# Three rounds of bracketing instead of four, the first shared by all partitions, and the eigenvectors computed beside layer 0

## The chip, the cores and the metric

The kernel runs on one core of a Trainium2 chip. The metric is the device time of one execution in microseconds. Inside the core five engines run their own instruction lists and meet at semaphores: TensorE (PE), VectorE (DVE), ScalarE (ACT), GpSimd (POOL) and SyncE (SP).

## What is computed

Four graph networks follow one another on x (128 graphs, 128 nodes, 128 features), each behind a layer norm and added back to x. Layer 0 has two mixings and ten LSTM steps, layer 1 works in the eigenbasis of a 128 by 128 Laplacian, layers 2 and 3 are two graph convolutions. What matters here:

```python
def _lstm_last(Wih, Whh, bih, bhh, xs):
    def step(carry, x_t):
        g = x_t @ Wih.T + h @ Whh.T + bias
        i, f, gg, o = jnp.split(g, 4, axis=-1)
        c = jax.nn.sigmoid(f) * c + jax.nn.sigmoid(i) * jnp.tanh(gg)
        h = jax.nn.sigmoid(o) * jnp.tanh(c)
# layer 0
h = relu(einsum('ts,bsh->bth', adj, x @ Wg0 + bg0))
h = relu(einsum('ts,bsh->bth', adj, h @ Wg1 + bg1))
for p in range(1, MAX_SKIP + 1):      # windows of 1, 2, 3 and 4 nodes
    last = _lstm_last(Wih[p - 1], Whh[p - 1], bih[p - 1], bhh[p - 1], wins)
    h = h.at[:, idx, :].set(last.reshape(Bv, nw, Hd))
# layer 1: U does not depend on x
_, U = jnp.linalg.eigh(L_norm)
agg = jnp.einsum('mn,bnd->bmd', U.T, features)
h = jax.nn.relu(agg @ W1 + b1)
return jnp.einsum('nm,bmd->bnd', U, h @ W2 + b2)
```

## The kernel before

The program goes through stages that end in a barrier of all engines: graph constants, `reduction_stage` (the Laplacian is made tridiagonal), `bands_stage` (its two diagonals are spread over all partitions), `layer0_stage`, `vectors_stage`, and layers 1, 2 and 3.

`layer0_stage` holds x in SBUF and takes it in eight iterations of two streams (s = 0 and 1) of eight graphs each. One iteration has 11 steps, the list `lstm`: (1,0,0) and (1,0,1) for window 1, then (p, j, 0) for p = 2, 3, 4 and j below p. At each step, for each stream, PE computes three or four gate tiles in PSUM, ACT applies sigmoid or tanh to each, DVE combines them into the cell (`cell_of`), ACT takes tanh of the cell, and DVE writes the new state (`state_of`), which PE needs for that stream's next step. While DVE waits, PE works for the other stream. Beside the steps go the front tiles of the next iteration (mixing and linear layers) and, in the steps (1,0,0) and (1,0,1), four transposes "back" for each stream and half, added to x by DVE (L1389). The order on each engine is the order in which the code is written.

The eigenvalue search runs on DVE between `cell_of` and `state_of`. Partition k looks for eigenvalue k. A round puts 32 points (`GRID`) into the partition's bracket and runs the Sturm recurrence for all of them over the 64 rows of each half of the matrix, both halves side by side: 64 calls of `advance`, three instructions of 128x64 each (L599, L600, L613), in four chunks of 16. A chunk begins with an instruction of 1024 elements (L594) and ends in `rescale` (seven instructions, L622 to L632). POOL turns a chunk into signs (L545), DVE compares neighbours and counts (`compare`, L557 and L563, 1024 elements each). At the end of a round `join_halves` (nine instructions, L641 to L650) and `end_round` (L658 to L668, with a reduction of 1024 elements) narrow the bracket 33 times, and `begin_round` starts the next. Four rounds take two iterations each. The tables `search_beside` and `compare_beside` say how many calls stand at each step and stream:

```python
search_beside = (
    dict(zip(lstm, ((0, 1), (1, 0), (1, 1), (3, 3), (1, 1), (2, 2), (3, 3), (1, 1), (1, 1), (2, 2), (1, 1)))),
    dict(zip(lstm, ((0, 1), (1, 0), (2, 2), (4, 4), (1, 1), (3, 3), (3, 3), (1, 1), (1, 1), (0, 0), (0, 0)))),
)
compare_beside = ({lstm[7]: 0}, {lstm[1]: 1, lstm[6]: 2, lstm[9]: 3})
```

`vectors_stage` then has the core to itself. DVE computes all 128 eigenvectors, one in each partition: a recurrence in eight spans of 16 rows (L772 to L782), the spans' joining (L786 to L823), pivots (L824 to L826), the twist and the factors (L830 to L856), five scans (L859), the norm with one POOL instruction, and the signs (L880 to L901). PE transposes the result (L740), multiplies it by the reduction's basis (L742, L743), and DVE copies both products out (L904 to L907).

## Time and profile before

| | us |
|---|---|
| median of 3 runs | 2171.93 (2171.27 to 2171.97) |
| profiled execution, its own time | 2169.31 |
| its span, first to last instruction | 2167.6 |
| layer 0's eight iterations (452.6 to 1238.3) | 785.7 |
| last instruction of layer 0 to first of layer 1 on DVE | 45.8 |

The span is what the trace shows; the execution's own time has 1.7 us around it. The profiled execution is 2.6 us below the median. Views of the trace give starts in us from the span's start. The idle time that a row shows in brackets stands before its first instruction, and behind the arrow is the instruction whose semaphore ended it. The granted clock of PE is 1.00 at 2.4 GHz and 0.50 at 1.2 GHz.

### The profile page before, as it was taken

Reading aid. Unit: us, or ns where it says so; the run is one execution under the profiler, and the core shown is the slowest. Engines: PE = TensorE matmul, PEld = TensorE weight load, DVE = VectorE, ACT = ScalarE, POOL = GpSimd, SP = SyncE. Lnnn points to the kernel's source line nnn. Section 1 sums busy time; section 2 is a strip of 40 time slices with the busy share of each in tenths; the row PEclk is TensorE's granted clock in tenths of the full one; section 3 lists DMA queues with packets and bytes.
Section 4 is the critical chain, followed back from the end, with each engine's and each line's share of the span. In section 5 each row is a group of like instructions: output and inputs, shape, how many; then the busy total and the mean of one; then the engine's idle time right before and its main releaser. Section 6 shows DMA issues by size and latency. Waiting matters only on the chain. (4 is left out here: it accounts for less than half of the span.)

```text
span 2167.6 us, 28046 instructions
## 1 busy us (share of the span) xinstructions
PE 1852.9 (85%) x7903; PEld 1275.8 (59%) x7903; DVE 1345.1 (62%) x5400; ACT 1276.4 (59%) x3263; POOL 361.5 (17%) x934
## 2 busy tenths in 40 slices
PE   4777777499899998999999709889687999999999
PEld 3556566457474756566674506556335676676676
DVE  5888888767877887778778776666472122121121
ACT  4666666476666666675656417787664544444542
POOL 3444444310200111110001012122000000000000
PEclk9999999999999999999999959999798999999999
DMA  5000000000000000000000000010140000000000
GB/s 205 1 1 1 1 1 1 1 1 1 1 1 0 1 0 1 1 1 1 1 1 1 1 7 39 40 40 20 52 143 1 20 20 16 15 20 11 20 20 20
DMA packets 14201, 39.42 MB, mean 18 GB/s; under 512 B 2784, under 2 KB 5216, under 8 KB 13664
## 3 DMA queue, kind: packets, MB, share of 16 engines
q1 hardware_dynamic: 14048, 37.65, 4.8%
q8 instruction: 64, 1.05, 0.2%
q14 instruction: 89, 0.73, 0.1%
HBM read 20.86 MB, written 16.78 MB: 17 GB/s over the span
## 5 line engine op out<-in xcount | busy, mean ns | idle before, releaser
L1333 ACT ACTIVATE layer_gates<-layer_bank,layer_weights_gate_bias 128x256 f32<-128x256 f32 (+2 forms) x624 | 333.5, 560 | 165.6 <-PE layer_bank L1276 154.6
L1276 PE MATMUL layer_bank<-layer_state,layer_weights_w_hh 128*128 128x256 f32 (+2 forms) x768 | 272.4, 436 | 0.0
L2044 PE MATMUL layer_bank<-layer_mixed,layer_w 128*128 128x512 f32 x512 | 223.5, 592 | 0.0
L1017 ACT ACTIVATE layer_normed<-network_x,layer_norm_shift,layer_norm_scale 128x128 f32<-128x128 f32 x400 | 164.7, 481 | 86.8 <-DVE layer_norm_shift L1009 86.8
L1274 PE MATMUL layer_bank<-layer_nodes_by_two,layer_weights_w_ih 128*128 128x512 f32 x416 | 200.9, 604 | 17.0 <-DVE layer_nodes_by_two L1414 17.0
L1003 POOL TENSOR_TENSOR layer_norm_scale<-layer_norm_variance,constant_neg_half 128x8 f32<-128x8 f32 x50 | 88.1, 1762 | 621.8 <-DVE layer_norm_variance L998 621.8
L1276 PEld LDWEIGHTS layer_bank<-layer_state,layer_weights_w_hh 128*128 128x128 f32 x768 | 145.3, 189 | 67.3 <-issue 30.6
L2044 PEld LDWEIGHTS layer_bank<-layer_mixed,layer_w 128*128 128x128 f32 x512 | 95.5, 190 | 111.4 <-issue 111.4
L545 POOL TENSOR_SCALAR multisection_signs<-multisection_polynomials 128x1088 f32<-128x1088 f32 x16 | 62.7, 3920 | 575.9 <-DVE multisection_polynomials L600 575.9
L1274 PE MATMUL layer_bank<-layer_nodes_by_four,layer_weights_w_ih 128*128 128x256 f32 x480 | 143.4, 393 | 16.9 <-DVE layer_nodes_by_four L1437 16.2
L320 PE MATMUL reduction_ps_av_rows<-graph_lap,reflectors_columns 128*128 128x127 f32 (+62 forms) x252 | 87.0, 442 | 78.0 <-DVE reflectors_columns L384 78.0
L2161 DVE COPY layer_last<-layer_bank 128x512 f32<-128x512 f32 x32 | 22.1, 690 | 210.6 <-PE layer_bank L2055 210.6
L1339 ACT ACTIVATE layer_cell_tanh<-layer_cell 128x256 f32<-128x256 f32 (+2 forms) x176 | 89.9, 511 | 99.2 <-DVE layer_cell L1396 77.6
L2106 ACT ACTIVATE layer_hidden<-layer_bank 128x512 f32<-128x512 f32 x128 | 75.5, 595 | 119.8 <-PE layer_bank L2044 119.8
L2148 DVE TENSOR_TENSOR network_x<-network_x,layer_back_bank 128x512 f32<-128x512 f32 x32 | 21.3, 686 | 197.0 <-PE layer_back_bank L2000 197.0
L1274 PE MATMUL layer_bank<-layer_nodes_by_three,layer_weights_w_ih 128*128 128x336 f32 x352 | 128.5, 460 | 5.3 <-DVE layer_nodes_by_three L1421 3.7
L1274 PEld LDWEIGHTS layer_bank<-layer_nodes_by_two,layer_weights_w_ih 128*128 128x128 f32 x416 | 75.7, 193 | 94.2 <-issue 72.4
L320 PEld LDWEIGHTS reduction_ps_av_rows<-graph_lap,reflectors_columns 128*128 128x128 f32 x252 | 63.2, 311 | 102.0 <-DVE reflectors_columns L384 102.0
L2055 PEld LDWEIGHTS layer_bank<-layer_w,layer_hidden 128*128 128x128 f32 x1024 | 116.9, 192 | 4.3 <-issue 4.3
L2055 PE MATMUL layer_bank<-layer_w,layer_hidden 128*128 128x128 f32 x1024 | 118.1, 275 | 0.0
L315 PE MATMUL reduction_ps_x<-reduction_spread 128*128 128x128 f32 (+62 forms) x252 | 87.2, 443 | 26.1 <-DVE reduction_spread L372 8.4
L1274 PEld LDWEIGHTS layer_bank<-layer_nodes_by_four,layer_weights_w_ih 128*128 128x128 f32 x480 | 89.8, 196 | 31.7 <-DVE layer_nodes_by_four L1437 17.9
(371 smaller groups left out, 3957.1 us busy)
## 6 DMA issues: line engine op xcount, KB each, us to landing
x_kept<-network_x SPq DMA_DIRECT2D x16, 512.0 KB, 2.6
network_x<-x_kept SPq DMA_DIRECT2D x16, 512.0 KB, 3.6
result<-network_x SPq DMA_DIRECT2D x32, 256.0 KB, 2.0
layer_weights_w_ih<-in_w_ihT SPq DMA_DIRECT2D x1, 1024.0 KB, 24.3
layer_weights_w_hh<-in_w_hhT SPq DMA_DIRECT2D x1, 1024.0 KB, 25.7
layer_w<-in_l_w SPq DMA_DIRECT2D x1, 512.0 KB, 4.0
layer_w<-in_l_w SPq DMA_DIRECT2D x1, 256.0 KB, 4.0
layer_weights_wg<-in_wg SPq DMA_DIRECT2D x2, 64.0 KB, 24.7
```

What stands on the lines that cost most here:

```text
L315: MM(ps_x[:, 0:1 + n], spread[:, first:first + 1].to_broadcast([P, P]), spread[:, first:1 + P], start=True, stop=True).then_inc(spread_rea ...
L320: MM(av_rows[:, 0:n], v.to_broadcast([P, P]), lap[:, first:], start=True, stop=True).then_inc(product_ready, 1)
L545: self.nc.gpsimd.tensor_scalar(self.sign[:], self.poly[:, q % 2, 1:CHUNK + 2, :], 0.0, 0.5, ALU.is_ge, ALU.subtract).then_inc(self.signs_r ...
L1003: self.rooted[s].done(self.nc.gpsimd.tensor_tensor(self.scale[s][:], self.variance[s][:], self.c["neg_half"][:], ALU.pow), "root")
L1017: ins = self.nc.scalar.activation(out[:, b, :], x[:, b, :], ACT.Relu, bias=self.shift[s][:, b:b + 1], scale=self.scale[s][:, b:b + 1])
L1274: mm = MM(out, w_ih[:, p - 1, q * P:(q + 1) * P], x, start=True, stop=(j == 0))
L1276: mm = MM(out, w_hh[:, p - 1, q * P:(q + 1) * P], state[s][:, 0:columns_of(p)], start=False, stop=True)
L1333: activated[s].done(A(gate[s][:, q, 0:n], gate_bank(s, step, q)[:, 0:n], ACT.Tanh if q == 2 else ACT.Sigmoid, bias=bias[:, k:k + 1]), (i, ...
L1339: activated[s].done(A(tanh[s][:, 0:n], cell[s][:, 0:n], ACT.Tanh), (i, "tanh", *step))
L2044: mm = MM(to[:], w2[:, k, m * P:(m + 1) * P], T2[s][:, k, :, :], start=(k == 0), stop=(k == 1))
L2055: mm = MM(to[:, b * P:(b + 1) * P], R[s][:, m, b, :], w3[:, m, :], start=(m == 0), stop=(m == 3))
L2106: activated[s].done(A(R[s][:, m, :, :], as_graphs(tile(s, ("lin2", h, m))[:]), ACT.Relu), ("relu2", h, m))
```

## The change

**The first round.** `ROUNDS` is 3, and `FIRST_GRID` is 16. In the first round all partitions search together: partition k takes 16 points of its own, at (16k + 1 .. 16k + 16) spacings, of a grid of 2048 over the whole interval. So each elementwise instruction has half the width (128x32 for 128x64, 512 elements for 1024). `sum_first` compares the counts with all 128 eigenvalue numbers (one instruction of 2048 elements) and sums over the points (one reduction of 2048 elements to 128); PE multiplies the result by a column of ones into the free front bank (`tally`), which sums over the partitions; `end_first` reads it. Rounds 2 and 3 are as before. Search memory is one tile, `multisection_memory`, with the same pieces in it.

**The eigenvectors.** The instructions of `vectors_stage` on DVE are cut into 31 pieces in a class `Vectors`, in the same order, and stand between `cell_of` and `state_of` in the last two iterations of layer 0, where the fourth round was. Their tiles lie in the memory of the search. Its 16 constants are set by POOL once round 3 is over. What is left, transpose, two products and three copies, is `basis_stage`, behind layer 0.

```diff
-ROUNDS = 4
+FIRST_GRID = 16
+ROUNDS = 3
...
+    def sum_first(self, dve):
+        V, g = self.nc.vector, FIRST_GRID
+        self.link(dve, 0, V.tensor_tensor(
+            self.at_most, self.ends[:, 3, 0:g].unsqueeze(1).to_broadcast([P, P, g]),
+            self.numbers[:].unsqueeze(2).to_broadcast([P, P, g]), ALU.is_le))
+        V.tensor_reduce(self.points_below[:], self.at_most, AX_X, ALU.add).then_inc(self.below_ready, 1)
+    def tally(self, pe, out, ones):
+        pe.wait_ge(self.below_ready, 1)
+        self.nc.tensor.matmul(out, self.points_below[:], ones, start=True, stop=True).then_inc(self.tally_ready, 1)
+    def end_first(self, dve, tally):
+        V = self.nc.vector
+        dve.wait_ge(self.tally_ready, 1)
+        V.tensor_tensor(self.T.start[:], tally, self.T.spacing[:], ALU.mult).then_inc(self.tally_taken, 1)
+        dve.wait_ge(self.tally_taken, 1)
+        self.link(dve, 0, V.tensor_scalar(self.T.spacing[:], self.T.spacing[:], 1.0 / (GRID + 1), None, ALU.mult))
...
+                        if (i, step, s) == (1, lstm[-1], 0):
+                            wait_for_reader(pe, 0, fronts[fronts.index((1, "back", 0)) - 1])
+                            search.tally(pe, front_bank[0][:, 0:1], c["ones"][:, 0:1])
+                        if (i, step, s) == (2, lstm[0], 0):
+                            pe.wait_ge(search.tally_taken, 1)
...
+            first_search_beside = (
+                dict(zip(lstm, ((0, 2), (1, 1), (1, 1), (3, 3), (1, 2), (2, 3), (3, 3), (2, 2), (2, 2), (2, 2), (2, 2)))),
+                dict(zip(lstm, ((0, 1), (1, 1), (2, 2), (4, 4), (1, 1), (3, 2), (0, 0), (0, 0), (0, 0), (0, 0), (0, 0)))),
+            )
...
+            first_compare_beside = ({lstm[6]: 0, lstm[9]: 1}, {lstm[4]: 2, lstm[6]: 3})
+            vectors_beside = (
+                dict(zip(lstm, ((0, 0), (0, 1), (1, 1), (1, 1), (1, 1), (1, 1), (1, 1), (1, 1), (1, 1), (1, 1), (1, 1)))),
+                dict(zip(lstm, ((0, 0), (0, 1), (1, 1), (1, 0), (1, 1), (1, 0), (1, 1), (1, 0), (1, 0), (1, 0), (0, 0)))),
+            )
...
-                        search.advance(dve, r, search_beside[part][step][s])
+                        if r == ROUNDS:
+                            vectors.advance(dve, vectors_beside[part][step][s])
+                        else:
+                            search.advance(dve, r, (search_beside if r else first_search_beside)[part][step][s])
...
+                        if i == 1 and s:
+                            if step == lstm[7]:
+                                search.join_halves(dve, 0)
+                            if step == lstm[8]:
+                                search.count_round(dve, 0)
+                            if step == lstm[9]:
+                                search.sum_first(dve)
+                            if step == lstm[10]:
+                                search.end_first(dve, front_bank[0][:, 0:1])
...
-            layer0_stage(nc, c, X, g, T, w)
-        vectors_stage(nc, c, T, basis, basisT)
+            layer0_stage(nc, c, X, g, T, w, basisT)
+        basis_stage(nc, c, T, basis, basisT)
```

`count_round` is the first part of what was `end_round` (the reduction and one instruction behind it).

On DVE, the last two steps of the second iteration stood like this before, from the last cell of step (4, 2, 0), stream 1, to the end of the round's joining (`layer_cell` and `layer_state` are the LSTM's, `multisection_...` the search's):

```order
L1405 TENSOR_TENSOR layer_cell<-layer_cell,layer_cell_input 128x256
L1442 TENSOR_TENSOR layer_nodes_by_four<-layer_gates,layer_cell_tanh 128x8x32
L1399 TENSOR_TENSOR layer_cell_input<-layer_gates 128x256
L1402 TENSOR_TENSOR layer_cell<-layer_gates,layer_cell 128x256
L1405 TENSOR_TENSOR layer_cell<-layer_cell,layer_cell_input 128x256
L641 TENSOR_TENSOR multisection_ends<-multisection_polynomials 128x32
```

And now, from the same cell of step (4, 2, 0):

```order
L1601 TENSOR_TENSOR layer_cell<-layer_cell,layer_cell_input 128x256
L700 TENSOR_TENSOR multisection_memory<-multisection_ends,tisection_eigenvalue_numbers 128x2048
L703 TENSOR_REDUCE ltisection_points_below_rows<-multisection_memory 128x128
L1613 TENSOR_TENSOR layer_state<-layer_gates,layer_cell_tanh 128x256
L1595 TENSOR_TENSOR layer_cell_input<-layer_gates 128x256
L1598 TENSOR_TENSOR layer_cell<-layer_gates,layer_cell 128x256
L1601 TENSOR_TENSOR layer_cell<-layer_cell,layer_cell_input 128x256
L1638 TENSOR_TENSOR layer_nodes_by_four<-layer_gates,layer_cell_tanh 128x8x32
L1595 TENSOR_TENSOR layer_cell_input<-layer_gates 128x256
L1598 TENSOR_TENSOR layer_cell<-layer_gates,layer_cell 128x256
L1601 TENSOR_TENSOR layer_cell<-layer_cell,layer_cell_input 128x256
L714 TENSOR_TENSOR tridiagonal_bracket_start<-layer_front_bank,tridiagonal_grid_spacing 128x1
```

Two instructions of 2048 elements now stand between cell and state of step (4, 2, 0); the joining stands three steps earlier, and in its old place is the reading of the tally (L714).

On PE, the new matmul stands at the same place, between the gates of step (4, 2, 0), stream 1, and those of step (4, 3, 0), stream 0, so that all gates behind it wait for L703:

```order
L1464 MATMUL layer_bank<-layer_nodes_by_four,layer_weights_w_ih 128x256
L1466 MATMUL layer_bank<-layer_state,layer_weights_w_hh 128x256
L708 MATMUL layer_front_bank<-constant_ones,ltisection_points_below_rows 128x1
L1464 MATMUL layer_bank<-layer_nodes_by_four,layer_weights_w_ih 128x256
L1466 MATMUL layer_bank<-layer_state,layer_weights_w_hh 128x256
```

Before, the gates' matmuls (L1274 and L1276, now L1464 and L1466) followed one another there.

On DVE, step (3, 2, 0), stream 1, of the last iteration was, from the third-last instruction of the recurrence to the state:

```order
L599 TENSOR_TENSOR multisection_next_term<-ltisection_shifted_diagonals,multisection_polynomials 128x64
L600 TENSOR_TENSOR multisection_polynomials<-multisection_next_term,multisection_coupled_term 128x64
L613 TENSOR_TENSOR multisection_coupled_term<-multisection_polynomials,tridiagonal_couplings 128x64
L557 TENSOR_TENSOR multisection_agreements<-multisection_signs 128x1024
L563 TENSOR_TENSOR ultisection_agreement_counts<-ultisection_agreement_counts,multisection_agreements 128x1024
L1434 TENSOR_TENSOR layer_nodes_by_four<-layer_gates,layer_cell_tanh 128x8x2x11
```

And now, with the piece `second_out` (the first two rows are its scans):

```order
L814 SCALAR_TENSOR_TENSOR multisection_memory<-multisection_memory 128x128
L814 SCALAR_TENSOR_TENSOR network_basisT<-multisection_memory 128x128
L1023 TENSOR_TENSOR multisection_memory<-network_basisT 128x128
L1024 TENSOR_REDUCE multisection_memory<-multisection_memory 128x1
L1630 TENSOR_TENSOR layer_nodes_by_four<-layer_gates,layer_cell_tanh 128x8x2x11
```

Two instructions of 1024 elements and three calls of `advance` (three rows each) gave way to four instructions of 128 elements. Nothing of the search is left in the last two iterations.

## Rows read from the trace of the kernel before

**Rows 1.** the page: busy time of each engine, share of the span and instructions.

```profile
PE 1852.9 (85%) x7903; PEld 1275.8 (59%) x7903; DVE 1345.1 (62%) x5400; ACT 1276.4 (59%) x3263; POOL 361.5 (17%) x934
```

**Rows 2.** busy time by stretch; the stretches are layer 0's eight iterations.

```profile
core 0: us, PE busy (x) PEld busy (x) DVE busy (x) ACT busy (x) POOL busy (x), PEclk, DMA share, GB/s
...
548.80:649.30 100.50, 93.82 (x372) 62.66 (x372) 81.36 (x253) 64.73 (x131) 13.21 (x5) 0.98 0.00 1
...
1052.50:1149.10 96.60, 91.95 (x373) 61.28 (x372) 72.86 (x210) 60.17 (x118) 7.08 (x2) 1.00 0.00 1
1149.10:1238.30 89.20, 77.43 (x262) 48.49 (x262) 71.94 (x204) 52.30 (x101) 8.60 (x3) 0.98 0.00 1
```

**Rows 3.** waits of PE in layer 0 by releaser: total us, times, longest.

```profile
PE layer_bank L1274 <- DVE layer_nodes_by_two L1414: 17.0, 14, 2.9
PE layer_bank L1274 <- DVE layer_nodes_by_four L1437: 16.2, 8, 4.2
```

**Rows 4.** timeline of PE: start us, us; in brackets idle time before it.

```profile
566.26 2.84 PE L1274 MATMUL layer_bank<-layer_nodes_by_two,layer_weights_w_ih 128*128 128x512 f32 x6 [2.92 <-DVE layer_nodes_by_two L1414]
...
618.65 1.78 PE L1274 MATMUL layer_bank<-layer_nodes_by_four,layer_weights_w_ih 128*128 128x256 f32 x5 [2.39 <-DVE layer_nodes_by_four L1437]
...
653.83 0.66 PE L1245 MATMUL layer_front_bank<-constant_ident,layer_nodes_by_four 128*128 128x128 f32 x4 [1.16 <-DVE network_x L1389]
...
1183.03 2.01 PE L1274 MATMUL layer_bank<-layer_nodes_by_three,layer_weights_w_ih 128*128 128x336 f32 x6 [2.13 <-DVE layer_nodes_by_three L1421]
...
1238.43 0.63 PE L1245 MATMUL layer_front_bank<-constant_ident,layer_nodes_by_four 128*128 128x128 f32 x4 [2.68 <-DVE layer_nodes_by_four L1442]
```

**Rows 5.** timeline of DVE and PE at step (3, 2, 0) of the last iteration.

```profile
1205.31 0.22 DVE L599 TENSOR_TENSOR multisection_next_term<-ection_shifted_diagonals,multisection_polynomials 128x64 f32<-128x64 f32 x1
...
1207.27 1.23 DVE L557 TENSOR_TENSOR multisection_agreements<-multisection_signs 128x1024 f32<-128x1024 f32 x1
...
1210.36 2.07 PE L1274 MATMUL layer_bank<-layer_nodes_by_four,layer_weights_w_ih 128*128 128x256 f32 x4 [4.18 <-DVE layer_nodes_by_four L1437]
```

**Rows 6.** busy time and granted clock (PEclk, after POOL) of one short stretch.

```profile
1209.90:1213.30 3.40, 2.94 (x7) 2.41 (x8) 1.92 (x8) 1.37 (x3) 0.00 (x0) 0.50 0.00 0
```

**Rows 7.** timeline from the end of layer 0 to the start of layer 1.

```profile
1238.20 1.91 DVE L658 TENSOR_REDUCE multisection_ends<-section_agreement_counts 128x32 f32<-128x1024 f32 x1
...
1242.51 1.28 DVE L1389 TENSOR_TENSOR network_x<-network_x,layer_bank 128x512 f32<-128x512 f32 x2
1244.88 0.21 DVE L758 TENSOR_SCALAR vectors_scalars<-tridiagonal_grid_spacing,ridiagonal_bracket_start 128x1 f32<-128x1 f32 x1 [1.09 <-POOL vectors_span_entries L733]
...
1261.79 1.95 DVE L824 RECIPROCAL tors_inverse_polynomials<-vectors_polynomials 128x288 f32<-128x288 f32 x1
...
1280.45 0.47 PE L740 MATMUL vectors_ps_z<-constant_ident,vectors_vectorsT 128*128 128x128 f32 x1 [40.52 <-DVE vectors_vectorsT L901]
...
1282.89 0.29 DVE L907 COPY network_basisT<-vectors_ps_basis 128x128 f32<-128x128 f32 x1
...
1289.61 0.29 DVE L987 BATCH_NORM_STATS2 layer_norm_stats<-network_x 128x6 f32<-128x128 f32 x1 [6.43 <-issue]
```

**Rows 8.** groups of DVE by line: names, shapes xcount | busy us, mean ns | idle before.

```profile
L594 DVE TENSOR_TENSOR ection_shifted_diagonals<-multisection_points,iagonal_diagonals_scaled 128x1024 f32<-128x1024 f32 x16 | 19.5, 1218 | 0.0
...
L658 DVE TENSOR_REDUCE multisection_ends<-section_agreement_counts 128x32 f32<-128x1024 f32 x4 | 7.7, 1919 | 0.0
...
L778 DVE TENSOR_TENSOR vectors_next_term<-vectors_span_solutions,ectors_shifted_diagonals 128x32 f32<-128x32 f32 x16 | 3.1, 192 | 0.5
...
L859 DVE TENSOR_TENSOR_SCAN vectors_vectorsT<-tors_factors_after_twist,vectors_work 128x128 f32<-128x128 f32 x2 | 0.8, 424 | 0.1
...
L115 DVE TENSOR_REDUCE graph_small<-graph_sums 128x1 f32<-128x128 f32 x1 | 0.3, 286 | 0.0
```

**Rows 9.** timeline of POOL and DVE beside a sign instruction.

```profile
1186.95 3.92 POOL L545 TENSOR_SCALAR multisection_signs<-multisection_polynomials 128x1088 f32<-128x1088 f32 x1 [37.09 <-DVE multisection_polynomials L600]
...
1187.17 0.99 DVE L623 SCALAR_TENSOR_TENSOR multisection_next_term<-multisection_polynomials,multisection_next_term 128x64 f32<-128x64 f32 x1
```

More of the change, by code:

```diff
@@ L1 @@
+import math
 from contextlib import ExitStack
@@ L521, in __init__, with take @@
         self.chain = t.sem("chain")
-    BEGIN, RESCALE, END = 3, 7, 15
-    LINKS = BEGIN + CHUNKS * (1 + CHUNK * 3 - 1 + RESCALE) + END
+    def take(self, *shape):
+        n = math.prod(shape)
+        piece = self.memory[:, self.taken:self.taken + n]
+        self.taken += n
+        names = "abcd"[:len(shape)]
+        return piece.rearrange(f"p ({' '.join(names)}) -> p {' '.join(names)}", **dict(zip(names, shape)))
     def first(self, pool):
@@ L1469, in _ @@
                 shift(1, s)
-            dve.wait_ge(search.set_up, 3)
+            dve.wait_ge(search.set_up, 5)
             search.begin_round(dve, 0)
```

590 lines of the change are left out of this document (351 added, 239 removed).

## The prediction

> **What bounds the kernel now.** I read the page first: PE is busy for 85% of the span [rows 1]. But layer 0 and the eigenvectors behind it are two different cases, so I went to the timeline at the seam [rows 7]. The reader should see there that the last DVE instruction of layer 0 ends at 1243.79 (1242.51 + 1.28), that PE is idle for 40.5 us before L740, and that layer 1 begins on DVE at 1289.61. These 45.8 us are one chain on DVE with nothing beside it, so every microsecond taken out of it is a microsecond of the result.
>
> The second view is the busy time of layer 0's iterations [rows 2]. PE is busy for 93.8 of 100.5 us in the second and 92.0 of 96.6 in the seventh, while DVE is at 81.4 and 72.9. PE sets the pace, and DVE matters only where PE stands still: 6.7 us in the second iteration, 4.7 in the seventh, 11.8 in the last. The waits say who ends these [rows 3]: DVE, in its writing of states. The timeline says why [rows 4, 5]. In the last iteration PE is idle for 4.18 us at 1210.36 because between the cell and the state of step (3, 2, 0) DVE did three recurrence calls (1205.31 to 1207.27, so 0.65 each) and a comparison of twice 1.22 us. I call such a lump between cell and state a hold. A hold of 4.4 us gave 4.18 of idle PE there, one of four calls (2.6 us) gave 2.13 at 1183.03, and the joining (nine instructions, near 2.1 us) gave 2.68 at 1238.43. In the second iteration a hold with the comparison gave 2.92 at 566.26 and 2.39 at 618.65. After such a pause the clock is at its low level: 1.2 GHz over 3.4 us at 1209.90 [rows 6]. At half speed that is 1.7 us of lost work for one pause.
>
> **The stage behind layer 0.** Removed: the barrier's wait for POOL's constants and all DVE work up to the transpose. What stays is 2.7 us from L740 to the end of L907 (1280.45 to 1283.18), 6.4 us to the first instruction of layer 1, and some 0.3 us of barrier in front: 9.4 of 45.8 us. **Gain 36.4 us.** I see no cover that could take it back, since nothing of layer 1 ran in the pause. PE still stands still for about 20 us before layer 1, so its cold start there stays as it is.
>
> **The last iteration.** The search leaves, and pieces 20 to 31 come: the stage's DVE work from 1244.88 to 1280.4 is 35.5 us in 31 pieces, so 1.15 us each. The idle times follow hold by hold. At (3, 2, 0) the hold goes from 4.4 to about 1.5 us (two scans of 0.42, two instructions near 0.29, and their gaps [rows 8]); 4.18 becomes 1.3: 2.8 gained, and the low clock with it, 1.7. At 1183.03 no piece stands: 2.0 gained. At 1238.43 none stands either, but the cell, tanh and state of the last step remain: 2.68 becomes 1.2, 1.5 gained. The rest of the 11.8 is 2.8 us in smaller waits, which I put at 0.6 with holds of 0.3 to 1.9: 2.2 gained. At the very end `end_round` ran from 1238.20 until the additions to x began at 1241.3 [rows 7]; only the additions remain: 3.0 gained. **Sum 13.2 us.** PE would be idle for some 3 us of this iteration, which is little, so this is the softest large term.
>
> **The seventh iteration.** 19 pieces come in and 32 recurrence calls go. Its 4.7 us of idle PE should halve: the longest piece is the one with the reciprocal of 1.95 us [rows 7], and it stands in the last step, where before a rescaling stood that was as long. **Gain 2.3 us.** POOL's 16 constants wait for the end of round 3 and are needed some 8 us later; they took 0.8 us at the seam, so they cost nothing; if POOL were late, DVE would stop in step (1, 0, 1), and with it all states behind.
>
> **The first round.** Narrower instructions: a 128x32 one takes 192 ns [rows 8] where a 128x64 one takes 220 [rows 5], so a call falls from 0.65 to about 0.56 us, and a comparison from 2.45 to about 1.4. The order matters more. No comparison stands in step (1, 0, 1) of the second iteration: 2.92 becomes 1.0. The hold at 618.65 falls to 1.4 us: 2.39 goes, and 1.7 of low clock with it. The other 1.4 us of that iteration become 1.0. At the start of the third, `end_round` made DVE late; the wait at 653.83 is the first of five that sum to 4.2 us; I keep 1.4. With 0.6 from the first iteration (its last step loses a rescaling) this is 1.9 + 2.4 + 1.7 + 0.4 + 2.8 + 0.6 = 9.8 us gained.
>
> Against it stands the handover, which adds two waits on PE. `sum_first` is an instruction of 2048 elements and a reduction of 2048. L594 takes 1218 ns for 1024 elements, and the reductions give two bounds: 286 ns for 128 elements in a row (L115), near 1.04 ns per element beyond a fixed part, and 1919 ns for 1024 elements in two dimensions with a stride (L658), 1.87 each [rows 8]. So the comparison is 2.3 us, the reduction 2.3 to 3.8. I take 2.3, since the reduction runs over 16 neighbours in memory. PE has nothing else queued in front of the tally: its gates of (4, 3, 0) for both streams stand behind it, ACT and DVE behind those. The cell ends some 0.5 us after PE's last gate, so PE is idle for 5.1 us (up to 6.7). A low clock costs 1.7, the matmul 0.4 (L740 took 0.47 [rows 7]), and the second wait, for the reading of the tally before the third iteration, 0.8. Sum 8.0 us. **Net gain 1.8 us**, between 5 and a loss of 1.
>
> **A rule weighed.** A sign instruction of POOL takes 3.92 us, and L623, started 0.22 us later, takes 0.99 instead of the 0.22 of its neighbours [rows 9]; so a sign instruction costs DVE 0.77 us, and the instructions behind L623 run at their usual speed beside it. The Trainium skill, "SBUF — State Buffer", section "Who interferes with whom", says that a DVE instruction with two SBUF inputs and a GpSimd instruction that reads SBUF share a port, and that the second to issue blocks until the first has finished. By that, the four sign instructions that go would free 4 x 3.7 = 15 us of DVE, by the row 3; the trace does not agree on the length, and no term above rests on it.
>
> **Sum.** 36.4 + 13.2 + 2.3 + 1.8 = 53.7 us. The profiled execution of 2169.31 us becomes 2115.6; the median is 2.6 above it, so 2171.9 - 53.7 = **2118.2 us**.
>
> **Rivals.** *The idle PE in layer 0 is not the holds'.* If what stops PE in the last two iterations is the chain gate, cell, tanh, state itself, thin there because no next front tiles run, only the seam, the tail of 3.0 and the first round move: 2171.9 - 41.2 = 2130.7. For it: the last iteration has the most idle time though no more search work than the second. Against: 4.18, 2.13 and 2.68 stand exactly behind holds of that size. 13%.
>
> *The handover costs more.* The reduction at 1.87 ns, and a low clock for two stretches instead of one: 8.0 + 1.5 + 1.7 = 11.2, and the joining and the counting, now inside window 4, become waits of 2 more: 2171.9 - 48.5 = 2123.4. 12%. The Trainium skill, "TensorE: Matmul & The Clock Gate", section "HAM oscillation — how this bites in real kernels", says that PE's clock is throttled again after a pause and speeds up only after renewed work, and so speaks against a new wait in the middle of dense gates; rows 6 agree.
>
> *More than forecast.* All waits of layer 0's first, second, seventh and last iteration but the handover go: another 6 us, 2112. 8%.
>
> *Slower than before.* Mechanism: pieces now stand at nearly every step and stream of the last two iterations; if each makes a pause long enough, the clock stays low there. PE has 169 us of work in them; at half speed for half of the 186 us, 93 x 0.5 = 46 us are lost, and if the pieces' 35.5 us are exposed as well, the time is 2171.9 - 41.2 + 46 + 35 = 2212. It decides from 41 us lost. Against: pauses of up to 1.3 us in the seventh iteration leave its clock at 1.00 [rows 2]. 3%.
>
> *The change does not do what it says* (the eigenvector work stays behind layer 0): excluded by the order, where its scans stand among the gates.
>
> **How the numbers follow.** The forecast has 64%. The range must reach the handover's bounds, both cheaper and dearer rivals: 2110 to 2132. Outside lie the slower case and the ends of the others. A measurement can tell about 0.2%, 4 us, from no change. Faster by more than that: 0.96; within it: 0.01; slower: 0.03.
>
> **What would show it.** Right: DVE has under 10 us between its last addition to x of layer 0 and its first instruction of layer 1; PE shows one wait near 5 us for the new reduction, with a low clock behind it, and one below 1 us at the third iteration's start; the last iteration takes 78 to 80 us up to its last state instead of 89.2, the seventh 94 to 95. Iterations three to six stay at 99.5 and 102 us. Wrong: idle PE in the last iteration behind steps with no piece, two or more low stretches there, a reduction near 3.8 us, or layers 1 to 3 (1289.6 to the end) longer or shorter than 878 us.

## Result and the profile after

The changed kernel takes 2108.5 us (median of four runs, 2106.7 to 2109.4) where the kernel before, measured beside it, takes 2171.6. The ratio is 0.971, with a 95% interval of 0.970 to 0.972: 63.1 us less, where the prediction had 53.7. The sign and the large terms held, and idle time of PE behind DVE's holds is what gave way; the size lies 1.5 us below the range. The profiled execution took 2109.35 us, 60.0 below that of the kernel before.

The page's line of busy times, which answers to [rows 1]:

```profile
PE 1849.8 (88%) x7905; PEld 1278.9 (61%) x7905; DVE 1269.0 (60%) x5148; ACT 1276.7 (61%) x3263; POOL 336.7 (16%) x932
```

PE has nearly the same work as before: it is busy for 3 us less, and the other 57 of the 60 us by which the span is shorter are time in which it no longer stands still. The stretches of layer 0's second, fourth, seventh and last iteration, up to the last state instruction of each, as in [rows 2], and under them layers 1 to 3:

```profile
core 0: us, PE busy (x) PEld busy (x) DVE busy (x) ACT busy (x) POOL busy (x), PEclk, DMA share, GB/s
...
545.70:645.80 100.10, 93.49 (x372) 62.93 (x371) 72.28 (x225) 65.56 (x132) 8.11 (x4) 0.97 0.00 1
...
743.20:843.70 100.50, 93.81 (x372) 62.78 (x372) 81.38 (x252) 64.75 (x131) 13.19 (x5) 0.98 0.00 1
1045.30:1137.60 92.30, 91.13 (x373) 61.57 (x372) 63.36 (x193) 60.25 (x118) 0.76 (x16) 1.00 0.00 1
1137.60:1215.90 78.30, 74.87 (x262) 47.84 (x262) 51.87 (x131) 52.54 (x102) 0.60 (x1) 1.00 0.00 1
...
1227.40:2107.60 880.20, 804.43 (x3904) 542.61 (x3904) 323.21 (x1301) 487.32 (x944) 84.05 (x76) 0.95 0.09 31
```

The last two iterations are the readable gain: 96.6 to 92.3 and 89.2 to 78.3 us, with idle time down from 4.7 to 1.2 and from 11.8 to 3.4. The second iteration is as long as before although DVE does 9 us less in it. The fourth (the row from 743.20) has the same instructions as before and will be used below. The waits of PE in layer 0, which answer to [rows 3]:

```profile
PE layer_bank L1464 <- DVE layer_nodes_by_two L1610: 11.5, 11, 2.9
PE layer_bank L1464 <- DVE layer_nodes_by_four L1633: 8.8, 6, 2.4
PE layer_front_bank L708 <- DVE ection_points_below_rows L703: 5.2, 1, 5.2
```

The two old kinds of wait fell from 33 to 20 us, and a new one stands third. The timeline of PE shows it, and the waits that answer to [rows 4, 5]:

```profile
634.16 0.56 PE L708 MATMUL layer_front_bank<-constant_ones,ection_points_below_rows 128*128 128x1 f32 x2 [5.23 <-DVE ection_points_below_rows L703]
...
644.91 0.66 PE L1435 MATMUL layer_front_bank<-constant_ident,layer_nodes_by_four 128*128 128x128 f32 x4 [0.69 <-DVE ridiagonal_bracket_start L714]
```

```profile
1192.10 1.13 PE L1464 MATMUL layer_bank<-layer_nodes_by_four,layer_weights_w_ih 128*128 128x256 f32 x4 [1.26 <-DVE layer_nodes_by_four L1633]
...
1216.01 0.63 PE L1435 MATMUL layer_front_bank<-constant_ident,layer_nodes_by_four 128*128 128x128 f32 x4 [1.18 <-DVE layer_nodes_by_four L1638]
```

The four waits were forecast at 5.1, 0.8, 1.3 and 1.2 us. With the first the clock is low, from the wait's last 1.4 us on, and twice as long as with the wait of [rows 6]. PE worked for 5.4 of these 6.8 us, so about 2.7 us are lost, where 1.7 had been put:

```profile
632.80:639.60 6.80, 5.44 (x14) 4.49 (x15) 1.97 (x3) 0.95 (x2) 0.00 (x0) 0.50 0.00 0
```

And the seam, which answers to [rows 7]: from the last state of layer 0 (1215.43 + 0.42) to the first instruction of layer 1 it is 11.6 us, where it was 51.3.

```profile
1215.43 0.42 DVE L1638 TENSOR_TENSOR layer_nodes_by_four<-layer_gates,layer_cell_tanh 128x256 f32<-128x256 f32 x1 [0.48 <-ACT layer_cell_tanh L1535]
...
1217.27 1.28 DVE L1585 TENSOR_TENSOR network_x<-network_x,layer_bank 128x512 f32<-128x512 f32 x2
...
1220.76 0.28 DVE L1092 COPY network_basisT<-basis_ps_basis 128x128 f32<-128x128 f32 x1
1227.46 0.29 DVE L1173 BATCH_NORM_STATS2 layer_norm_stats<-network_x 128x6 f32<-128x128 f32 x1 [6.42 <-issue]
```

Set side by side, the two profiled executions differ by: start and first four iterations 7.2 us (5.6 of them up to the end of the third iteration and 1.6 in the fourth), fifth and sixth nothing, seventh 4.3, last 10.9, seam 39.7, and layers 1 to 3 2.1 the other way. That is the 60.0. What remained to be found: whether the first round really gives 7 us and not 1.8, and by what.

### The profile page after: what moved, and what is told of

The parts are those of the page before. It is cut to its first block and busy times, and to the rows that moved or that the text cites. A ratio compares the mean times of both kernels' runs of the same rounds, so it can differ in the third digit from the quotient of the medians.

```text
span 2107.6 us, 27767 instructions
## 1 busy us (share of the span) xinstructions
PE 1849.8 (88%) x7905; PEld 1278.9 (61%) x7905; DVE 1269.0 (60%) x5148; ACT 1276.7 (61%) x3263; POOL 336.7 (16%) x932
## 5 line engine op out<-in xcount | busy, mean ns | idle before, releaser
L1466 PE MATMUL layer_bank<-layer_state,layer_weights_w_hh 128*128 128x256 f32 (+2 forms) x768 | 273.9, 438 | 0.0
L1464 PE MATMUL layer_bank<-layer_nodes_by_two,layer_weights_w_ih 128*128 128x512 f32 x416 | 199.1, 601 | 11.8 <-DVE layer_nodes_by_two L1610 11.5
L1466 PEld LDWEIGHTS layer_bank<-layer_state,layer_weights_w_hh 128*128 128x128 f32 x768 | 146.5, 191 | 67.2 <-issue 30.5
L1464 PE MATMUL layer_bank<-layer_nodes_by_four,layer_weights_w_ih 128*128 128x256 f32 x480 | 142.3, 391 | 8.8 <-DVE layer_nodes_by_four L1633 8.8
L1464 PE MATMUL layer_bank<-layer_nodes_by_three,layer_weights_w_ih 128*128 128x336 f32 x352 | 128.1, 459 | 2.9 <-DVE layer_nodes_by_three L1617 1.5
L1464 PEld LDWEIGHTS layer_bank<-layer_nodes_by_two,layer_weights_w_ih 128*128 128x128 f32 x416 | 75.2, 192 | 87.6 <-issue 71.6
L322 PEld LDWEIGHTS reduction_ps_av_rows<-graph_lap,reflectors_columns 128*128 128x128 f32 x252 | 63.2, 312 | 101.9 <-DVE reflectors_columns L386 101.9
L1464 PEld LDWEIGHTS layer_bank<-layer_nodes_by_four,layer_weights_w_ih 128*128 128x128 f32 x480 | 89.4, 195 | 22.3 <-DVE layer_nodes_by_four L1633 10.1
L317 PEld LDWEIGHTS reduction_ps_x<-reduction_spread 128*128 128x128 f32 x252 | 63.1, 311 | 62.9 <-DVE reduction_spread L410 54.3
```

What stands on the lines that cost most here:

```text
L317: MM(ps_x[:, 0:1 + n], spread[:, first:first + 1].to_broadcast([P, P]), spread[:, first:1 + P], start=True, stop=True).then_inc(spread_rea ...
L322: MM(av_rows[:, 0:n], v.to_broadcast([P, P]), lap[:, first:], start=True, stop=True).then_inc(product_ready, 1)
L1464: mm = MM(out, w_ih[:, p - 1, q * P:(q + 1) * P], x, start=True, stop=(j == 0))
L1466: mm = MM(out, w_hh[:, p - 1, q * P:(q + 1) * P], state[s][:, 0:columns_of(p)], start=False, stop=True)
```

## Experiments

The length of each iteration in us, between the ends of their last state instructions, from the profile of each kernel. A stretch of low clock is worth up to 1.7 us in it. The medians are from several executions; where the two disagree, the text says so:

| kernel | 1 | 2 | 3 | 4 | 5 | 6 | 7 | 8 | median us |
|---|---|---|---|---|---|---|---|---|---|
| before | 96.2 | 100.5 | 99.5 | 102.2 | 99.5 | 102.0 | 96.6 | 89.2 | 2171.6 |
| changed | 93.6 | 100.0 | 97.4 | 100.5 | 99.5 | 102.1 | 92.3 | 78.3 | 2108.5 |
| pieces behind | 93.6 | 100.5 | 97.5 | 100.5 | 99.5 | 102.2 | 90.0 | 78.0 | 2142.4 |
| old first round | 96.1 | 102.2 | 99.5 | 102.2 | 99.5 | 102.1 | 92.2 | 78.3 | 2116.9 |
| no handover | 93.6 | 91.6 | 96.6 | 100.5 | 99.6 | 102.2 | 92.2 | 78.4 | 2099.9 |
| tally later | 93.6 | 93.9 | 96.7 | 101.8 | 99.5 | 101.9 | 92.2 | 78.3 | 2103.4 |
| comparisons moved | 93.5 | 100.6 | 97.4 | 94.0 | 99.5 | 94.0 | 92.2 | 78.3 | 2094.1 |
| wide, new places | 97.4 | 92.6 | 96.6 | 100.5 | 99.5 | 101.9 | 92.2 | 78.4 | 2102.2 |
| narrow, old places | 92.8 | 95.0 | 98.5 | 100.5 | 99.5 | 101.9 | 92.2 | 78.3 | 2104.8 |
| hidden holds | 93.5 | 91.8 | 96.6 | 93.0 | 97.3 | 93.0 | 92.3 | 78.3 | 2079.6 |
| and tables | 92.0 | 92.3 | 94.2 | 93.8 | 94.9 | 93.9 | 92.3 | 78.3 | 2072.4 |
| and added holds | 92.0 | 92.3 | 94.2 | 93.8 | 95.0 | 93.8 | 94.3 | 78.3 | 2076.4 |

The theory behind the prediction is the hold: PE stands still by what DVE does between cell and state. Its rival is that the chain gate, cell, tanh, state stops PE by itself.

**The pieces behind layer 0.**

```diff
-                        if r == ROUNDS:
-                            vectors.advance(dve, vectors_beside[part][step][s])
-                        else:
+                        if r < ROUNDS:
                             search.advance(...)
...
                     front(s, (ITERATIONS - 1, "back", h))
+            vectors.advance(dve, Vectors.PIECES)
```

> The changed kernel (2108.5 us) with all 31 pieces of the eigenvectors in one row behind layer 0's last addition to x, so that the last two iterations hold neither search nor pieces. Three readings. By the sizes of my forecast (first round 1.8, seventh iteration 2.3, last iteration 13.2 gained over the kernel before, seam nothing): 2171.6 - 17.3 = 2154 us. If instead layer 0 gained what its iterations show in the profile of the changed kernel and only the pieces' 35.5 us return: 2144 us, perhaps 1 to 2 less, since even the small holds of the pieces go; the wait of 1.26 us at step (3, 2, 0) of the last iteration then falls below 0.5, and the seventh and last take 91 to 92 and 77 to 78 us. If idle PE in the last two iterations belongs to the chain of gate, cell, tanh and state and not to what DVE does between cell and state, they stay at 92.3 and 78.3 us and all waits of the changed kernel there stay.

Measured: 2142.4 us, ratio to the kernel before 0.986 (0.985 to 0.988), 33.9 above the changed kernel. The seam has its idle PE back, and the wait at step (3, 2, 0) of the last iteration is down from 1.26 to 0.47:

```profile
1191.32 1.90 PE L1464 MATMUL layer_bank<-layer_nodes_by_four,layer_weights_w_ih 128*128 128x256 f32 x7 [0.47 <-DVE layer_nodes_by_four L1633]
```

```profile
1253.94 0.45 PE L1080 MATMUL basis_ps_z<-constant_ident,network_basisT 128*128 128x128 f32 x1 [37.09 <-PEq L1267]
```

So beside layer 0 the pieces cost 2.5 us in two iterations (92.3 + 78.3 against 90.0 + 78.0, before rounding) and save 35.7 of idle PE at the seam (37.09 against 1.37). With DVE empty between cell and state, the last iteration is idle for 2.0 of 78.0 us. That is the chain's own part; the other 10 of the 11.8 us before were holds. The rival falls. The sizes of the forecast, which gave 2154, fall too: 2142 is what the iterations show.

**The first round alone.** The edit puts round 0 into the branch of the others (`width` returns `GRID`, tables `search_beside` and `compare_beside`, `end_round` at its end) and drops `sum_first`, `tally` and `end_first`.

> The changed kernel with its first round as in the kernel before (32 points, instructions of 64 and 1024 elements, old places, no sum over partitions); one narrowing of the bracket by 33 is left out, since three such rounds do not suffice. It differs from the changed kernel by the new first round alone. My forecast gave that round a net gain of 1.8 us: 2110.3. The iterations of the two profiles say about 7 us: 2115.5, with the first two iterations at 96.2 and 100.5 us and the five waits of 4.2 us at the start of the third back. If the difference in iterations one to four was chance of the clock and not the round, it is 2108 to 2110.

Measured: 2116.9 us, ratio 0.975 (0.973 to 0.976): the new first round is worth 8.4 us, not 1.8. The first three iterations are those of the kernel before, but for one more low stretch in the second (102.2 for 100.5). By the profiles 6.8 of the 8.4 us lie in the first three iterations (5.2 against the kernel before, which lacks that stretch), and 1.7 in the fourth, where both kernels have the same instructions and the changed one has a low stretch less.

**Without the handover.**

```diff
-                        if (i, step, s) == (1, lstm[-1], 0):
-                            wait_for_reader(pe, 0, fronts[fronts.index((1, "back", 0)) - 1])
-                            search.tally(pe, front_bank[0][:, 0:1], c["ones"][:, 0:1])
-                        if (i, step, s) == (2, lstm[0], 0):
-                            pe.wait_ge(search.tally_taken, 1)
...
-                            if step == lstm[9]:
-                                search.sum_first(dve)
-                            if step == lstm[10]:
-                                search.end_first(dve, front_bank[0][:, 0:1])
```

> The changed kernel without the sum over partitions: the comparison and reduction of 2048 elements, the matmul, both waits and the two instructions that read the result are left out, so the brackets are wrong. My forecast priced the handover at 8.0 us: 2100.5. The waits of the profile after (5.23 and 0.69 us on PE, 6.8 us at half clock, 0.4 of matmul) say 9.7: 2098.8. If DVE's other work there (joining and counting in the steps ahead) becomes the wait instead, less than 4 comes back: 2105 or more.

Measured: 2099.9 us, ratio 0.967 (0.965 to 0.968), so 8.6 us for the handover, where I had 8.0. The second iteration has 0.7 us of idle PE left:

```profile
547.10:638.70 91.60, 90.92 (x372) 61.16 (x371) 67.60 (x221) 65.23 (x132) 8.10 (x4) 1.00 0.00 1
```

The handover was sized nearly right (9.2 us by the first three iterations). What was wrong is what stands against it: the round without handover is 17.0 us cheaper than the old one (2116.9 - 2099.9), and I had 9.8. By the first three iterations it is 16.0, or 14.4 against the kernel before: 2.6 in the first, 8.9 in the second, 2.9 in the third.

**Width or place.** The new round has narrower instructions at other places. Two kernels, both without handover, have one of the two each: `width` returns `GRID` at the new places, and 16 points stand at the old ones.

> The kernel without handover (2099.9 us) with 32 points in the first round instead of 16: instructions of 64 and 1024 elements at the new places. The sum over partitions is left out, and the brackets are wrong. Against that kernel only the width differs; against the one with the old first round (2116.9) only the places (and where the round's end is counted). If places decide: 2100 to 2102. If the width decides: 2113 to 2117. By the holds, one wait comes back: in the first iteration a comparison and three calls stand at step (3, 2, 0), 4.4 us again as in the second before, worth 2.4 us and 1.7 of low clock, and 1 elsewhere: 2105.

> The changed kernel with 16 points in the first round at the old places, and no sum over partitions, so the brackets are wrong. Against the kernel with the old first round (2116.9) only the width differs. If places decide: 2115 to 2117. If the width decides: 2100 to 2103. By the holds: the comparison at step (3, 2, 0) of the second iteration with three calls takes 3.1 instead of 4.4 us, so 2.40 us of wait become near 1.1, 2.92 near 1.8, 1.2 near 0.6, the waits at the start of the third iteration fall by 1.7, and two low stretches (3.4) may go: 2108.

Measured: 2102.2 us (0.968, 0.965 to 0.972) with the places alone, and 2104.8 (0.970, 0.968 to 0.973) with the width alone. Against the old round's 2116.9, places alone give 14.7 us, width alone 12.1, both together 17.0. The first of these is loose, since its four times go from 2095.9 to 2105.5. By the first three iterations places alone give 11.2 us, width alone 11.5, both 16.0. They do not add up, since they take away the same waits, and neither can be called the larger. At the new places `end_round` is also missing from the start of the third iteration, and the 2.9 us gained there (96.6 for 99.5) are counted with the places. First two iterations, wide at the new places, then narrow at the old ones:

```profile
453.30:550.70 97.40, 91.97 (x363) 60.58 (x362) 80.63 (x269) 66.20 (x134) 11.86 (x4) 1.00 0.00 1
550.70:643.30 92.60, 90.99 (x372) 61.16 (x371) 74.57 (x221) 65.01 (x132) 11.88 (x4) 1.00 0.00 1
```

```profile
453.10:545.90 92.80, 91.50 (x364) 60.72 (x362) 65.54 (x235) 67.49 (x136) 8.09 (x4) 1.00 0.00 1
545.90:640.90 95.00, 91.69 (x372) 61.43 (x372) 72.63 (x253) 65.15 (x132) 8.11 (x4) 1.00 0.00 1
```

In the second iteration either alone gives most of it: 102.2 becomes 92.6 by the places, 95.0 by the width, and 91.6 by both. In the first only the width helps (96.1 to 92.8); there the new places cost something, since 42 calls stand in it instead of 32.

The narrow kernel at the old places also shows how a wait follows its hold. Its comparisons take 1.4 us instead of 2.45, and three calls some 0.3 less. The wait of 2.92 became 1.84, that of 2.39 became 1.02:

```profile
561.63 2.84 PE L1464 MATMUL layer_bank<-layer_nodes_by_two,layer_weights_w_ih 128*128 128x512 f32 x6 [1.84 <-DVE layer_nodes_by_two L1604]
...
612.25 1.56 PE L1464 MATMUL layer_bank<-layer_nodes_by_four,layer_weights_w_ih 128*128 128x256 f32 x6 [1.02 <-DVE layer_nodes_by_four L1627]
```

So what a hold is shortened by comes off the wait behind it in full.

**The tally later.** The matmul goes behind stream 0's gates, and its result is read in stream 0:

```diff
-                        if (i, step, s) == (1, lstm[-1], 0):
+                        if (i, step, s) == (1, lstm[-1], 1):
...
+                        if (i, step, s) == (1, lstm[10], 0):
+                            search.end_first(dve, front_bank[0][:, 0:1])
                         if i == 1 and s:
...
-                            if step == lstm[10]:
-                                search.end_first(dve, front_bank[0][:, 0:1])
```

> The changed kernel with the tally's matmul one place later on PE, behind the gates of step (4, 3, 0) of stream 0 and ahead of stream 1's, and with its result read one place earlier on DVE (stream 0 of the last step). DVE's hold of 4.6 us stays. If the 5.2 us of idle PE are the place of the matmul in PE's queue, PE does its 3.4 us of gates first, waits near 2 us for stream 1's state, and the wait of 0.69 us goes: 3.1 + 0.7 less, and 0 to 3.4 us of low clock: 2101 to 2105. If the hold alone decides, whatever PE has in front: 2108.5.

Measured: 2103.4 us, ratio 0.968 (0.967 to 0.970), 5.1 less. DVE's hold is the same. The wait is 3.4 us shorter, the length of stream 0's gates (eight rows like the first, from 629.77 on), and no low clock follows. By the iterations this is 6.1 us in the second and 0.7 in the third, and the fourth is 1.3 longer, by its clock:

```profile
632.80 0.59 PE L1466 MATMUL layer_bank<-layer_state,layer_weights_w_hh 128*128 128x256 f32 x2
635.17 0.35 PE L708 MATMUL layer_front_bank<-constant_ones,ection_points_below_rows 128*128 128x1 f32 x2 [1.78 <-DVE ection_points_below_rows L703]
```

So a hold costs what it exceeds the work that PE can still do before it needs the hold's result. I call this the covered hold; it says where a hold may stand, and the next kernels test it.

**Comparisons moved.**

```diff
-            compare_beside = ({lstm[7]: 0}, {lstm[1]: 1, lstm[6]: 2, lstm[9]: 3})
+            compare_beside = ({lstm[7]: 0}, {lstm[2]: 1, lstm[7]: 2, lstm[9]: 3})
```

> The changed kernel with two comparisons of rounds 2 and 3 at other steps, each still between cell and state of stream 1: chunk 1's from step (1, 0, 1) to (2, 0, 0), chunk 2's from (3, 2, 0) to (4, 0, 0). The same work, the same holds in length. Theory of the covered hold: a hold of stream 1 costs only what it exceeds the gates of stream 0 in the next step; after (1, 0, 1) and (3, 2, 0) come steps with three gate tiles of one matmul each, after (2, 0, 0) and (4, 0, 0) steps with eight matmuls (6.9 and 3.4 us). The waits of 2.92 and 2.40 us in the fourth and sixth iteration go (10.6 us), and three stretches of low clock (5.1 us): 2093, and both iterations at 93.5 to 95.5 us instead of 100.5 and 102.1. Rival, DVE's work as such must be done before the state wherever it stands: the waits move with the comparisons, 2106 to 2110.

Measured: 2094.1 us, ratio 0.965 (0.962 to 0.968), 14.4 us less than the changed kernel by two numbers in a table (14.6 by the two iterations' lengths). The fourth and sixth iteration take 94 us. DVE's work in them is what it was, 81.1 of 81.4 us in the fourth:

```profile
744.70:838.80 94.10, 92.20 (x372) 61.26 (x372) 81.10 (x253) 64.64 (x131) 12.68 (x5) 1.00 0.00 1
...
938.20:1032.20 94.00, 92.11 (x372) 61.26 (x372) 80.98 (x253) 64.60 (x131) 12.67 (x5) 1.00 0.00 1
```

```profile
759.76 2.84 PE L1464 MATMUL layer_bank<-layer_nodes_by_two,layer_weights_w_ih 128*128 128x512 f32 x6 [0.51 <-DVE layer_nodes_by_two L1610]
```

This wait was 2.92 us with the comparison of 2.45 us in front of the state. Nothing came back at the new places.

**Hidden holds.** With that edit, `join_halves` of rounds 2 and 3 at `(lstm[9], 0)` and `count_round` at `(lstm[10], 0)` instead of the iteration's end; `sum_first` cut in two, its comparison at `(lstm[9], 0)` and its reduction at `(lstm[9], 1)`; and the tally later.

> The changed kernel with every large hold moved ahead of a step with eight matmuls per stream. Comparisons as in the kernel before this one; in rounds 2 and 3 the joining stands in step (4, 2, 0), stream 0, and the counting in (4, 3, 0), stream 0, instead of at the seam between iterations; of the handover the comparison of 2048 elements stands in stream 0 and the reduction in stream 1 of step (4, 2, 0), the matmul ahead of stream 1's gates of the last step, and its result is read in stream 0 of that step. Nothing is left out. By the covered hold: comparisons 15.7 us less, the handover's 5.2, 0.7 and 3.4 us, and 2 of the 4.2 us at the start of the fifth iteration: 2108.5 - 27 = 2081.5. If joining, counting and sums make waits of about 1 us each at their new places: 2086 to 2090. If the low clock comes back at other places: up to 2092.

Measured: 2079.6 us (2079.0 to 2080.4), ratio 0.959 (0.956 to 0.961). Second and fourth iteration:

```profile
546.30:638.10 91.80, 91.12 (x374) 61.39 (x373) 71.87 (x225) 65.27 (x132) 8.11 (x4) 1.00 0.00 1
...
734.70:827.70 93.00, 91.08 (x370) 60.92 (x371) 82.89 (x255) 63.13 (x129) 12.72 (x5) 1.00 0.00 1
```

The second is within 0.2 us of the one without any handover, so the sum over partitions costs nothing here. PE's clock is full in all of layer 0.

**Tables.** The calls of `advance` in the same manner, for instance in the first iteration of rounds 2 and 3:

```diff
-((0, 1), (1, 0), (1, 1), (3, 3), (1, 1), (2, 2), (3, 3), (1, 1), (1, 1), (2, 2), (1, 1))
+((0, 1), (1, 0), (2, 3), (3, 3), (2, 2), (3, 2), (2, 1), (1, 1), (2, 2), (1, 0), (0, 0))
```

> The kernel with every large hold ahead of a step with eight matmuls (2079.6 us), and besides this the recurrence calls redistributed in the same manner: fewer at (1, 0, 1), (2, 1, 0) and (3, 2, 0), no end of a chunk in the last step of an iteration. Waits of PE that should go by the theory of the covered hold: 1.16 and 1.18 at (4, 0, 0) of the third and fifth iteration, 1.31 twice at the start of the fourth and sixth, most of 1.04 and 0.94 in the first: 6 us, 2073.5 to 2076. If the waits only come out at other steps, since DVE is busy for 83 of 93 us in the fourth and sixth iteration: 2079 to 2081.

Measured: 2072.4 us (2071.8 to 2076.3), ratio 0.956 (0.955 to 0.957). It is the fastest of all, 36 us below the changed kernel. Of the 7.2 us against the hidden holds the iterations show 4.1, and most of the rest lies in layers 1 to 3 (875.4 us for 878.0), which no edit touched. The third iteration falls from 96.6 to 94.2 and the fifth from 97.3 to 94.9, but in both a new wait of 1.25 us came up before stream 1's gates of step (3, 1, 0), and the fourth is 0.8 longer. A chunk now ends between cell and state of the step before, which makes a hold of 5.3 us (678.85 to 684.16) there:

```profile
684.73 0.85 PE L1466 MATMUL layer_bank<-layer_nodes_by_three,layer_weights_w_ih 128*128 128x336 f32 x2 [1.25 <-DVE layer_state L1615]
```

**Added holds.** The rule on holds that were put in for it, in a stretch without waits:

```diff
+                        if (i, s) == (6, 1) and step in ((2, 0, 0), (3, 2, 0), (4, 1, 0)):
+                            for n in range(2):
+                                V.tensor_reduce(added[n][:], group_of(X, 5, n), AX_X, ALU.add)
```

> The fastest kernel so far (2072.4 us) with three holds put in where no wait of PE stands: in the seventh iteration, stream 1, two reductions of 1024 elements (near 1.1 us each, so near 2.3) between cell and state at (2, 0, 0), (3, 2, 0) and (4, 1, 0). They only read x and write tiles that nobody reads. By the covered hold: at (2, 0, 0) no wait, since stream 0's eight matmuls of (2, 1, 0) take 6.9 us; at (3, 2, 0), where three matmuls follow, the hold with the piece is 3.4 us, and by 4.4 giving 2.4 a wait near 1.4 us; at (4, 1, 0), with 3.4 us of gates and 0.9 of front tile behind it, 0 to 0.5. Total 1.4 to 2 us, and 1.7 more if the clock falls: 2073.8 to 2076.5. If DVE's work costs wherever it stands: 6.9 us, 2079.

Measured: each reduction took 1.21 us, so three holds of 2.4. The seventh iteration is 2.1 us longer (94.3 against 92.3), nearly all by one wait, at the step with three matmuls behind it:

```profile
1078.96 1.56 PE L1466 MATMUL layer_bank<-layer_nodes_by_four,layer_weights_w_ih 128*128 128x256 f32 x6 [1.81 <-DVE layer_nodes_by_four L1635]
```

The other two cost nothing. The median of 2076.4 us is less sharp than the profile, since single executions went from 2072.1 to 2079.1.

**The changed kernel again.**

> The changed kernel as it is, again. My forecast took its median to lie 2.6 us above its profiled execution, as in the kernel before; its four times lay around 2108.5, 0.8 below the profiled 2109.35. If that offset belongs to the kernel, the median here stays at 2108 to 2109; if it is the spread of single executions, profiled execution and median differ by another amount, of either sign, up to 3 us.

Measured: 2107.8 us (2107.2 to 2108.7), ratio 0.972 (0.970 to 0.973), and its profiled execution took 2107.7. The median lies 0.1 us above the profiled execution here and lay 0.8 below it before. Layers 1 to 3 took 877.9 us in this profile and 880.2 in the first.

## Why the prediction was too small

Forecast and measured, by the profiled executions (in us gained). The first round's rows are the first three iterations, of the kernel before, the one without handover and the changed one:

| term | forecast | measured |
|---|---|---|
| seam, with the tail of `end_round` | 36.4 + 3.0 | 39.7 |
| last iteration up to its last state | 10.2 | 10.9 |
| seventh iteration | 2.3 | 4.3 |
| first round, its gain | 9.8 | 14.4 (17.0 by medians) |
| first round, the handover | -8.0 | -9.2 (-8.6 by medians) |
| first round, net, with 0.4 at the start | 1.8 | 5.6 |
| fourth iteration, same instructions | 0 | 1.6 (8.4 by medians with the row above) |
| layers 1 to 3 | 0 | -2.1 |
| profiled execution to median | 0 | 3.1 |

**Seam: right.** From the last addition (1217.27 + 1.28) to layer 1 it is 8.9 us, where I had 9.4.

**Last iteration: right, hold by hold.** 1.26 and 1.18 us where 1.3 and 1.2 stood, and 78.3 us where 78 to 80 did. A wait of 0.43 stayed where 2.13 had been, where the forecast left 0.1.

**Seventh iteration: too small.** The step that failed is "its 4.7 us of idle PE should halve". The profile has two waits above 0.25 us in it, 0.46 at its start and 0.82 at its end; the rest has gone. I took the rescaling's place in the last step for as long a hold as the piece with the reciprocal, and did not ask how much PE has in front of each.

**First round: the term that failed.** The handover was right in each part but one: 5.23 us for 5.1, 0.69 for 0.8, the reduction 2.29 us for 2.3, but 6.8 us of low clock instead of 3.4, so about 2.7 lost instead of 1.7. The step that failed is the 9.8 us of gains against it, mis-sized in the first two iterations. "0.6 from the first iteration" was 2.6. The width shortens every hold in it, not the rescaling alone: the waits of 1.21 us behind step (3, 2, 0) and of 1.31 at its end are gone, and the kernel with narrow instructions at the old places shows 3.3 there. The second iteration was put at 6.4 us (1.9 + 2.4 + 1.7 + 0.4) and gave 8.9. Of its idle time the forecast left 2.0 us, and 0.7 is left without the handover. "2.92 becomes 1.0" became 0.40:

```profile
560.64 2.84 PE L1464 MATMUL layer_bank<-layer_nodes_by_two,layer_weights_w_ih 128*128 128x512 f32 x6 [0.40 <-DVE layer_nodes_by_two L1610]
```

"The other 1.4 us of that iteration become 1.0" became 0.3. The third iteration's term was right, 2.9 us for 2.8, and the sign that iterations three to six stay as they were contradicted it. The fourth iteration, whose instructions did not change, gained 1.6 us: it has the same waits and one stretch of low clock less. In both profiles of the changed kernel it takes 100.5 us, in those of the six experiments that leave it alone between 100.5 and 102.2. Why the clock falls once less there stays open.

**What unites these misses** is that small waits were given a remainder without looking at their holds. Taking the comparison's 2.45 us off 2.92 leaves 0.5, and I had written 1.0. Of the first iteration's waits of 1.2 and 1.3 us I took 0.6 off in all, and of the seventh iteration's I took half. A wait is what a hold exceeds its cover, the work that PE still has in its queue. So what a hold is shortened by comes off the wait in full, until nothing of it is left. The rule was in the rows: 4.4 us at (3, 2, 0) gave 2.39 us in the second iteration and 4.18 in the last [rows 4, 5]. In the second, two groups of front matmuls of 0.9 us each stand beside the gates in front of this wait, and in the last none (its rows go from gates to gates between 1197.8 and 1210.4):

```profile
613.01 1.05 PE L1237 MATMUL layer_front_bank<-layer_weights_wg,layer_hidden 128*128 128x128 f32 x8
613.90 1.46 PE L1274 MATMUL layer_bank<-layer_nodes_by_four,layer_weights_w_ih 128*128 128x256 f32 x6
615.20 1.05 PE L1237 MATMUL layer_front_bank<-layer_weights_wg,layer_hidden 128*128 128x128 f32 x8
```

The difference, 1.8 us, is their cover.

**Offset: an assumption without ground.** "The median is 2.6 above it" carried the distance of a profiled execution from the median over to another kernel. It was 2.3 us above it by the four runs now known, and in the changed kernel it was 0.8 below; this alone is 3.1 us of the 9.4 missed, and more than the 1.5 by which the time lies outside the range. The others are 3.8 for the first round, 2.0 and 0.7 for the last two iterations, 0.3 for the seam and 1.6 for the fourth iteration, less 2.1 for layers 1 to 3. The repetition shows no fixed distance. Layers 1 to 3 went the other way by luck; without them 11.5 us would have been missed.

**Layers 1 to 3** have the same instructions, and took 880.2 us at a mean granted clock of 0.95 instead of 878.0 at 0.96. The changed kernel's second profile has 877.9, and those of the experiments go from 873 to 880 us. It is spread and not an effect of the change, but is as large as a small term.

**The rivals.** That idle PE belongs to the chain (2130.7) is refuted by the empty iterations. Of the dearer handover (2123.4) one part came, the low clock over two stretches; the reduction took 2.29 us, and the joining and counting made no wait. "More than forecast" (2112) had the right mechanism, all small waits going, at 8%, and even it stopped short. The slower case never came near, as the clock is full in both last iterations. The rule that was weighed stays where it was: no run here took the sign instructions away alone, and no term needed the 15 us. In the narrow first round the sign instruction takes 2.03 us and the instruction beside it 0.51 instead of 0.19, so what that one loses falls with the sign instruction, from 0.77 to 0.32 us.

## What to carry to other kernels

Before pricing a step of work that one engine does between two others, write down what the waiting engine has in its own queue at that place. The work costs what it exceeds that, so the same 2.4 us made a wait of 1.8 us, or none, by where they stand, and a place in the queue can be worth as much as an instruction's length: the tally one place later gave 5.1 us, two numbers of a table 14.4. And a shortened hold should be priced by taking its whole shortening off the wait, down to zero.

## What was not expected

**The clock and single waits.** In the changed kernel's fourth and sixth iteration the same two waits, 2.9 and 2.4 us, stand 53 us apart. In the sixth the clock fell behind both, each time for 3.4 us. In the fourth it fell behind the second alone. The changed kernel's second profile has the same pattern, and so have those with the pieces behind, without the handover and with narrow instructions at the old places, so it is not just the spread of single executions. With the tally later it was the other way round in both iterations: 6.8 us behind the first and none behind the second. No wait of up to 1.84 us was followed by low clock in layer 0 in any of these profiles. So a wait of 2.4 to 2.9 us was followed by 0 to 6.8 us of low clock and cost up to 3.4 us more, and no run here shows what decides it. The Trainium skill, "TensorE: Matmul & The Clock Gate", section "HAM oscillation — how this bites in real kernels", describes a clock that is throttled again at each pause of a loop; these rows agree on the handover's 5.2 us, and on shorter waits in part.

**Two reductions.** Over 16 neighbours, 2048 elements took 2.29 us, 1.1 ns each; over two dimensions with a stride, 512 took 1.03 us and 1024 took 1.92 [rows 8], 2.0 and 1.9 ns each. The groups of DVE in the first iterations of the changed kernel:

```profile
L703 DVE TENSOR_REDUCE ection_points_below_rows<-multisection_memory 128x128 f32<-128x2048 f32 x1 | 2.3, 2286 | 0.0
...
L688 DVE TENSOR_REDUCE multisection_ends<-multisection_memory 128x16 f32<-128x512 f32 x1 | 1.0, 1035 | 0.0
```
